# Causal mask of a float32 attention: GpSimd selects in the probabilities in place of bf16 products in the scores, with a new order of side tasks

## Chip, cores and metric

The kernel runs on one core of a Trainium2 chip. The metric is device time in microseconds of one execution; the time before is 1144.42 us, the median of three runs (1140.67 to 1144.87).

## What is computed

A macaron block: half a mixture-of-experts layer, causal attention, half a mixture-of-experts layer again, each behind a layer norm and added to its input. Everything is float32, with 2048 tokens of 128 features. The change is in the attention alone: 16 heads of 64, keys and values by way of a 64-wide latent, rotary positions.

```
scores = einsum('bhsd,bhtd->bhst', q, k) / sqrt(D)
causal = triu(full((S, S), -inf), k=1)
probs  = softmax(scores + causal[None, None], axis=-1)
out    = einsum('bhst,bhtd->bhsd', probs, v)
```

## The kernel before, in words

Each engine has a program of its own, written by hand, and they meet at semaphores. The first mixture-of-experts layer takes the time up to about 134 us, the last one the time from about 1070 us on; between them stands the attention, in eight *pairs* of heads. The programs of the first and the last pair are written out; the six between are one loop with a register.

A pair is four *units*, one for each block b of 512 queries, and unit b has 4b + 4 *steps*, one for each 128 keys i: 40 steps a pair. In a step, for each of the two heads:

- TensorE makes scores with the keys on the partitions, 128 x 512, in PSUM (`scores`, lines 837 to 857): two products that together hold q and k split into high and low parts (line 849, line 851; the second also subtracts each query's shift, its row maximum). The last four steps of a unit (i >= 4b) are diagonal: only the queries from q0 = 128 (i - 4b) on are made, so they are 512, 384, 256 and 128 wide, and a third, bf16 product (line 855) adds -1e30 above the diagonal of the 128 x 128 corner.
- ScalarE takes the exponentials into one of four slots of `probs` (`exps`, line 1121), once the slot's sum and value products of four steps before are done.
- GpSimd adds the slot, both heads at once, to `rowacc` (line 546), step after step; each sum waits for the one before. The first two slots of a unit are added in one instruction.
- TensorE multiplies the slots with the latents (`pv`, lines 820 to 835). It does this for two steps at a time, at odd steps, for the steps i - 3 and i - 2; those of a unit's last two steps come in the next unit's step 1.

Beside the steps stand *tasks*, by a plan written out by hand (`PLAN`, lines 58 to 74): for each step a list before the value products and a list behind them. Every engine walks the same list and does its own part. The tasks are:

- "proj blk kind": TensorE projects q or k of the next unit or pair (line 759), ScalarE makes four turned copies in PSUM (line 1095); "split": VectorE applies the rotary factors and splits into high and low parts (lines 1330 to 1341). SyncE then moves the parts into place with eight DMAs a block (`move_split`, lines 417 to 436); before the queries' DMAs it waits until the scores of unit 3's steps no longer need the old data.
- "max blk tt c": TensorE makes scores of 128 queries with the queries on the partitions, row tiled (line 772, and for the diagonal blocks bf16 mask products at line 778), into one of two PSUM bank pairs, the *duo*, in turn; VectorE takes the row maximum (line 1348). There are 40 a pair. "colmax" and "shift" turn a block's maxima into the shift row (lines 1355, 788, 1103).
- "rowsum": TensorE sums `rowacc` of the unit before over the partitions (line 815), after all of that unit's sums on GpSimd (`acc_done`); VectorE takes reciprocals. "outproj": the output projection of that unit (line 802), which VectorE scales and adds to x (line 1376).
- "weights" and "out_weights": copies of the next pair's weights.

The "max" tasks keep the true row maximum of the masked scores, so they need their own mask, and the change leaves that one as it is.

Of the kernel before, what the change touches and what calls it, by code (L numbers as in the profile page):

```python
# [22 lines left out]
BF16 = mybir.dt.bfloat16  # L23
# [4 lines left out]
P = 128  # L28
# [30 lines left out]

# [1 line left out]

# [3 lines left out]

# [3 lines left out]

# [4 lines left out]
]  # L74
# [133 lines left out]


def accs_until(p, b, i):  # L210

    while i < 0:
        b, i = (b - 1, i + UNIT_STEPS[b - 1]) if b > 0 else (NC - 1, i + UNIT_STEPS[NC - 1])
        p = p - 1 if b == NC - 1 else p
    ops = max(1, ACC_OPS[b][i])
    return p * ACCS + (ACC_START[b] + ops)
# [34 lines left out]
def macaron_kernel(nc, x_in, wq, w_kv_down, w_k_up, w_v_up, wo, controller, f1, bias, f2,  # L251
                   rope_cos, rope_sin, tie, out):
    persistent, ffn_memory, attn_memory = ExitStack(), ExitStack(), ExitStack()
    with persistent:
        def sb(name, shape, dtype=F32, stack=persistent):
            return stack.enter_context(nc.sbuf_tensor(name, shape, dtype))
# [15 lines left out]
        half_causal = sb("half_causal", [P, 2, P], BF16)  # L272
        causalT_bf = sb("causalT_bf", [P, P], BF16)
        ones_col = sb("ones_col", [P, 1])
# [72 lines left out]
        def sem(name):  # L347
# [7 lines left out]

        pool_const, halves_ready, zeroed, blocks_zeroed, hidden_zeroed = map(
            sem, ["pool_const", "halves_ready", "zeroed", "blocks_zeroed", "hidden_zeroed"])
        wprep_mm, wprep_out = sem("wprep_mm"), sem("wprep_out")
# [104 lines left out]
        def _(pool):  # L463
# [3 lines left out]
            nc.gpsimd.memset(causal_bf[:, :], 0.0).then_inc(pool_const, 1)  # L467
            nc.gpsimd.memset(causalT_bf[:, :], 0.0).then_inc(pool_const, 1)
            nc.gpsimd.memset(ones_col[:, :], 1.0).then_inc(pool_const, 1)
            nc.gpsimd.memset(zero_col[:, :], 0.0).then_inc(pool_const, 1)  # L470
            pool.wait_ge(pool_const, 6)
            for m, one in ((ident, 1.0), (ident_bf, 1.0)):
# [3 lines left out]
                                    pattern=[[-1, P]], channel_multiplier=1).then_inc(pool_const, 1)  # L476
            nc.gpsimd.affine_select(out=causalT_bf[:, :], in_=causalT_bf[:, :], compare_op=ALU.is_ge, fill=NEG, base=0,
                                    pattern=[[1, P]], channel_multiplier=-1).then_inc(pool_const, 1)

# [45 lines left out]
            def pair_steps(p, last_pair):  # L525
                for b in range(NC):
                    for i in range(UNIT_STEPS[b]):
# [4 lines left out]
                        slot = probs[:, (UNIT_START[b] + i) % 4, :, :]  # L532
                        pool.wait_ge(exp_done, 2 * (n + 1))
                        acc = rowacc[:, b % 2, :, q0:512]
                        if i == 0:
# [14 lines left out]
            pair_steps(0, False)  # L550
            with pool.Fori(1, PAIRS - 1) as p:
                pair_steps(p, False)
# [7 lines left out]
        def _(pe):  # L560
            pe.wait_ge(pool_const, 10)

# [257 lines left out]
            def pv(p, b, i):  # L820
# [6 lines left out]
                q0 = 128 * max(diag, 0)  # L827
                pe.wait_ge(exp_done, 2 * (n + 1))
                if i == 0:
                    wait(pe, o_ready, 4 * p + b)  # L830
# [6 lines left out]
            def scores(p, b, i):  # L837
# [9 lines left out]
                for h in range(2):  # L847
                    wait(pe, exp_done, 2 * n + h - 1)
                    nc.tensor.matmul(psum[:, h, q0:512], k_twice[:, h, keys], q_split[:, h, cols],  # L849
                                     start=True, stop=False)  # L850
                    done = nc.tensor.matmul(psum[:, h, q0:512], k_ones[:, h, keys],  # L851
                                            q_shift[:, h, cols], start=False, stop=i < 4 * b)
                    if i >= 4 * b:

                        done = nc.tensor.matmul(psum[:, h, q0:q0 + P], ident_bf[:, :],  # L855
                                                causalT_bf[:, :], start=False, stop=True)
                    done.then_inc(scores_ready, 1)
# [85 lines left out]
        def _(act):  # L943
# [75 lines left out]

            act.wait_ge(pool_const, 10)  # L1020
            for half in range(2):
# [445 lines left out]
```

## Time and profile before

| | |
|---|---|
| median of 3 runs | 1144.42 us (1140.67 to 1144.87) |
| the profiled execution | 1137.76 us, span 1135.4 us |
| busy: TensorE, its weight loads | 1029.2 us (91%), 612.5 us (54%) |
| busy: VectorE, ScalarE, GpSimd | 768.4, 613.2, 641.4 us |
| mean granted TensorE clock | 0.956 |
| chain that ended last | TensorE 69%, VectorE 12%, ScalarE 8%, DMA 4% |

The profile shows one execution; times in it count from its first instruction. PE is TensorE's products, PEld its weight loads, DVE is VectorE, ACT ScalarE, POOL GpSimd, SP SyncE; a q behind one of these means the engine's sequencer. A row of the timeline has a start and a length in us, the engine, the line, and what it writes and reads; equal neighbours are merged (x2), and square brackets give the idle time ahead of it and what ended that. The length of a TensorE product is from its start to a modelled end, and lengths of neighbours overlap, so spacing is read from the starts.

### The profile page before, as it was taken

To read this page: it belongs to the slowest core of one execution; us is meant where nothing else is said; L and a number is where in the kernel's file an instruction comes from. 1 tells how busy PE (TensorE), PEld (TensorE's weight loads), DVE (VectorE), ACT (ScalarE), POOL (GpSimd) and SP (SyncE) were. 2 spreads that over 40 slices of the span, in tenths; PEclk is the share of its full clock that TensorE was granted. 3 is DMA by queue.
4 is the path that set the end of the run, shared out by engine and by line. 5 is a ranking of instruction groups with operands and counts; after the bars stand their busy time and mean duration, and the time that the engine had idled before them with its cause. 6 is when DMAs were issued, how large, how long until landed. Compare 5 with 4: busy or idle time off the path is not lost.

```text
span 1135.4 us, 19464 instructions
## 1 busy us (share of the span) xinstructions
PE 1029.2 (91%) x6590; PEld 612.5 (54%) x6590; DVE 768.4 (68%) x1251; ACT 613.2 (54%) x1163; POOL 641.4 (56%) x339
## 2 busy tenths in 40 slices
PE   4696699899989999999999999999999989998868
PEld 3575355555554555455546554655465545653446
DVE  8668677657766676667666766676658675756575
ACT  4755354655475537554665466545644564544644
POOL 4303156675667556846683667466846684575730
PEclk9995599999999999999999999999999999998989
DMA  8023320242024201510150106020512042200311
GB/s 245 2 75 77 90 57 1 56 112 57 1 57 112 55 0 43 123 39 17 25 141 20 35 3 145 20 53 0 141 26 55 0 117 50 56 1 0 106 44 38
DMA packets 40137, 65.19 MB, mean 57 GB/s; under 512 B 6720, under 2 KB 12064, under 8 KB 39840
## 3 DMA queue, kind: packets, MB, share of 16 engines
q1 hardware_dynamic: 40096, 64.64, 22.4%
q8 instruction: 26, 0.43, 0.2%
q14 instruction: 15, 0.12, 0.0%
HBM read 13.24 MB, written 1.05 MB: 13 GB/s over the span
## 4 chain that ended last, share of the span: by engine, by line
PE 69%; DVE 12%; ACT 8%; DMA 4%; issue 4%; SPq 2%; POOL 1%; ACTq 0%; DVEq 0%; POOLq 0%
PE psum L832 18%; PE psum L849 13%; PE psum L772 10%; PE psum L851 9%; ACT psum L1095 5%; DMA k_sides<-parts 4%; PE psum L759 3%; PE psum L815 3%; PE psum L698 2%; PE psum L802 2%; PE psum L788 1%; PE psum L855 1%; DVE row_max L1348 1%; DVE xn L1195 1%; ACT probs L1121 1%
## 5 line engine op out<-in xcount | busy, mean ns | idle before, releaser
L546 POOL TENSOR_TENSOR rowacc<-probs,rowacc 128x1024 f32<-128x1024 f32 (+3 forms) x264 | 522.1, 1978 | 120.2 <-ACT probs L1121 105.8
L1121 ACT ACTIVATE probs<-psum 128x512 f32<-128x512 f32 (+3 forms) x640 | 315.2, 531 | 352.8 <-PE psum L851 195.4
L1348 DVE TENSOR_REDUCE row_max<-psum 128x2 f32<-128x1024 f32 (+3 forms) x320 | 333.1, 1063 | 130.2 <-PE psum L778 70.3
L849 PE MATMUL psum<-q_sides,k_sides 128*128 128x512 f32 (+3 forms) x640 | 276.1, 432 | 13.6 <-ACT probs L1121 12.6
L832 PE MATMUL psum<-probs,latent 128*64 128x512 f32 (+3 forms) x1280 | 276.5, 554 | 0.0
L851 PE MATMUL psum<-q_sides,k_sides 128*128 128x512 f32 (+3 forms) x640 | 237.6, 371 | 0.0
L849 PEld LDWEIGHTS psum<-q_sides,k_sides 128*128 128x128 f32 x640 | 123.2, 193 | 111.4 <-ACT probs L1121 51.3
L546 POOL TENSOR_TENSOR rowacc<-probs 128x1024 f32<-128x1024 f32 x24 | 57.3, 2386 | 192.6 <-ACT probs L1121 192.6
L772 PE MATMUL psum<-k_sides,q_sides 64*128 64x512 f32 (+3 forms) x640 | 140.9, 461 | 26.9 <-DMA k_sides<-parts 16.7
L1095 ACT COPY psum<-psum 32x512 f32<-32x512 f32 x256 | 141.4, 552 | 31.6 <-PE psum L759 24.0
L832 PEld LDWEIGHTS psum<-probs,latent 128*64 128x64 f32 x1280 | 79.4, 139 | 118.6 <-issue 89.3
L851 PEld LDWEIGHTS psum<-q_sides,k_sides 128*128 128x128 f32 x640 | 123.4, 193 | 9.6 <-issue 0.7
L772 PEld LDWEIGHTS psum<-k_sides,q_sides 64*128 64x128 f32 x640 | 59.9, 188 | 114.7 <-issue 69.8
L1330 DVE TENSOR_TENSOR rope_a<-psum,cos_sb 128x512 f32<-128x512 f32 x64 | 45.2, 706 | 103.5 <-ACT psum L1095 102.6
L1376 DVE SCALAR_TENSOR_TENSOR x_sb<-psum,rinv,x_sb 128x128 f32<-128x128 f32 x256 | 72.0, 344 | 27.9 <-PE psum L802 26.0
L815 PEld LDWEIGHTS psum<-ones_col,rowacc 128*128 128x128 f32 x512 | 62.2, 193 | 2.1
L815 PE MATMUL psum<-ones_col,rowacc 128*128 128x1 f32 x512 | 59.8, 247 | 0.0
L855 PE MATMUL psum<-causalT_bf,ident_bf 128*128 128x128 bf16 x256 | 59.1, 231 | 0.0
L1103 ACT ACTIVATE q_sides<-psum 1x512 fp32r<-1x512 f32 x64 | 37.6, 587 | 35.8 <-PE psum L788 34.1
L1335 DVE TENSOR_TENSOR psum<-psum,rope_a 128x512 f32<-128x512 f32 x64 | 44.8, 700 | 7.0 <-DVE psum L1332 0.5
L1339 DVE CAST parts<-psum 128x512 fp32r<-128x512 f32 x64 | 44.3, 692 | 3.4
L546 POOL TENSOR_TENSOR rowacc<-probs,zero_col 128x1024 f32<-128x1024 f32 x8 | 15.1, 1892 | 55.5 <-ACT probs L1121 55.5
(113 smaller groups left out, 959.9 us busy)
## 6 DMA issues: line engine op xcount, KB each, us to landing
q_sides<-parts SPq DMA_DIRECT2D x64, 256.0 KB, 3.6
k_sides<-parts SPq DMA_DIRECT2D x64, 256.0 KB, 3.7
q_sides<-parts SPq DMA_DIRECT2D x64, 128.0 KB, 3.6
k_sides<-parts SPq DMA_DIRECT2D x64, 128.0 KB, 2.9
f_sb<-in_L_ffn_f_dram SPq DMA_DIRECT2D x2, 2048.0 KB, 9.1
x_sb<-in_L_attn_x_dram SPq DMA_DIRECT2D x4, 256.0 KB, 3.5
cos_sb<-in_rope_cos_dram SPq DMA_DIRECT2D x4, 256.0 KB, 4.9
sin_sb<-in_rope_sin_dram SPq DMA_DIRECT2D x4, 256.0 KB, 6.6
```

The costliest lines, as they stand in the source:

```text
L546: nc.gpsimd.tensor_tensor(acc, slot[:, :, q0:512], before, ALU.add).then_inc(acc_done, 1)
L772: last = nc.tensor.matmul(psum[:, bank + 1 - h, 0:n], q_split[rows, h, q0:q0 + P], k_twice[rows, h, 512 * c:512 * c + n], start=True, stop ...
L815: last = nc.tensor.matmul(psum[:, 7, TPC * h + tt:TPC * h + tt + 1], rowacc[:, b % 2, h, P * tt:P * tt + P], ones_col[:, :], start=True, s ...
L832: last = nc.tensor.matmul(psum[64 * h:64 * h + 64, 6, q0:512], latent[:, i, :], probs[:, (UNIT_START[b] + i) % 4, h, q0:512], start=i == 0 ...
L849: nc.tensor.matmul(psum[:, h, q0:512], k_twice[:, h, keys], q_split[:, h, cols], start=True, stop=False)
L851: done = nc.tensor.matmul(psum[:, h, q0:512], k_ones[:, h, keys], q_shift[:, h, cols], start=False, stop=i < 4 * b)
L855: done = nc.tensor.matmul(psum[:, h, q0:q0 + P], ident_bf[:, :], causalT_bf[:, :], start=False, stop=True)
L1095: nc.scalar.copy(psum[to:to + 32, bank + 1, :], psum[of:of + 32, bank, :]).then_inc(turned_ready, 1)
L1121: nc.scalar.activation(probs[:, (UNIT_START[b] + i) % 4, h, q0:512], psum[:, h, q0:512], ACT.Exp, scale=DH ** -0.5).then_inc(exp_done, 1)
L1330: nc.vector.tensor_tensor(rope_a[:, kind, :], straight, cos_sb[:, cols], ALU.mult).then_inc(cos_part, 1)
L1348: nc.vector.reduce_max(row_max[:, :, tt, blk % 2, c:c + 1], psum[:, 2 + 2 * turn:4 + 2 * turn, 0:n], AX_X).then_inc(duo_free[turn], 1)
L1376: added = nc.vector.scalar_tensor_tensor(out=tok, in0=psum[:, 2 + 2 * turn + h, P * tt:P * tt + P], scalar=rinv[:, TPC * h + tt:TPC * h + ...
```

## The change

The third product of a diagonal step and its constant go. GpSimd, once a diagonal slot's exponentials are there, sets the entries above the diagonal of the 128 x 128 corner to zero, in place, one select for each head, waits for both, and then adds the slot as before. The value products of a diagonal step wait for the masks as well. GpSimd's loop over the six middle pairs is unrolled. The plan is a new one: the same tasks, placed at other steps.

```diff
 PLAN = [
-    [("shift 1, max 2 0 2", "max 2 1 0"), ("max 2 0 0", "max 2 2 0"), ("", "max 2 0 1"), ("rowsum", "outproj")],
-    [("proj 3 0", "split 3 0, proj 3 1"), ("rowsum, split 3 1", ""), ("", "max 2 1 1"), ("", "max 2 3 2"),
-     ("max 2 2 2", ""), ("max 2 3 1, max 2 2 1", "max 3 3 3"), ("", "max 2 3 0, out_weights"),
-     ("max 2 1 2", "colmax 2, shift 2, max 3 0 3, outproj")],
-    [("rowsum, max 3 1 1, weights 0", "max 3 0 0"), ("", "max 3 0 1"), ("", "max 3 1 0"),
-     ("max 3 1 2, max 3 0 2", ""), ("max 3 3 2", "outproj"), ("max 3 3 1", "max 3 2 0"), ("max 3 2 1", "max 3 3 0"),
-     ("", "max 3 1 3"), ("max 3 2 3, proj 0 0", ""), ("max 3 2 2", ""), ("colmax 3", "shift 3"), ("", "")],
-    [("proj 0 1", ""), ("split 0 0, split 0 1, rowsum", ""), ("outproj", "proj 1 0"), ("", "split 1 0"),
-     ("proj 1 1, split 1 1", ""), ("", "max 0 0 0"), ("max 0 1 0", "max 0 3 0"), ("proj 2 0", ""), ("", ""),
-     ("split 2 0, proj 2 1, split 2 1", ""), ("max 1 3 0", ""), ("", "max 1 0 0"), ("", "max 0 2 0, max 1 0 1"),
-     ("", "colmax 0, max 1 1 0, max 1 1 1"), ("shift 0, max 1 2 0", ""), ("max 1 2 1", "max 1 3 1, colmax 1")],
+    [("max 2 0 0, shift 1, max 2 3 1", "max 2 0 2"), ("max 2 1 0", ""), ("max 2 2 0", ""), ("rowsum", "outproj")],
+    [("proj 3 0, proj 3 1", ""), ("split 3 0, rowsum", "split 3 1"), ("max 2 2 2", ""), ("", "max 2 3 0, max 2 1 1"),
+     ("out_weights", "max 2 0 1"), ("max 2 2 1", "max 2 1 2, max 2 3 2"), ("", "max 3 3 3, max 3 0 0"),
+     ("", "colmax 2, shift 2, max 3 0 3, outproj, max 3 1 1")],
+    [("weights 0, rowsum", ""), ("max 3 3 2, max 3 3 0", ""), ("max 3 0 1, max 3 3 1", ""), ("", "max 3 0 2"),
+     ("max 3 2 1", "outproj"), ("", "max 3 1 3"), ("", "max 3 2 3"), ("max 3 1 2", "max 3 1 0, max 3 2 2"),
+     ("proj 0 0", ""), ("max 3 2 0, colmax 3", ""), ("shift 3", ""), ("", "")],
+    [("", "proj 0 1, split 0 0, split 0 1"), ("rowsum", ""), ("outproj", ""), ("proj 1 0", "split 1 0"),
+     ("", "proj 1 1"), ("split 1 1", "max 0 0 0"), ("max 0 1 0", "max 0 3 0"), ("proj 2 0, split 2 0", ""), ("", ""),
+     ("proj 2 1", ""), ("", "split 2 1"), ("", "max 1 0 0"), ("max 0 2 0", "max 1 0 1"),
+     ("colmax 0, max 1 1 1, max 1 1 0", ""), ("shift 0, max 1 3 0, max 1 2 0", ""),
+     ("max 1 2 1", "max 1 3 1, colmax 1")],
 ]
...
+def masks_until(p, b, i):
+    return 32 * p + 8 * b + 2 * (i - 4 * b + 1)
@@ -531,6 +532,14 @@
                         pool.wait_ge(exp_done, 2 * (n + 1))
+                        if i >= 4 * b:
+                            for h in range(2):
+                                kept = nc.gpsimd.affine_select(out=slot[:, h, q0:q0 + P], in_=slot[:, h, q0:q0 + P],
+                                                               compare_op=ALU.is_ge, fill=0.0, base=0,
+                                                               pattern=[[1, P]], channel_multiplier=-1)
+                                kept.then_inc(masked, 1)
+                            pool.wait_ge(masked, masks_until(p, b, i))
                         acc = rowacc[:, b % 2, :, q0:512]
...
-            with pool.Fori(1, PAIRS - 1) as p:
+            for p in range(1, PAIRS - 1):
                 pair_steps(p, False)
@@ -826,6 +835,8 @@
                 pe.wait_ge(exp_done, 2 * (n + 1))
+                if diag >= 0:
+                    wait(pe, masked, masks_until(p, b, i))
@@ -849,11 +860,7 @@
                     done = nc.tensor.matmul(psum[:, h, q0:512], k_ones[:, h, keys],
-                                            q_shift[:, h, cols], start=False, stop=i < 4 * b)
-                    if i >= 4 * b:
-                        done = nc.tensor.matmul(psum[:, h, q0:q0 + P], ident_bf[:, :],
-                                                causalT_bf[:, :], start=False, stop=True)
+                                            q_shift[:, h, cols], start=False, stop=True)
                     done.then_inc(scores_ready, 1)
```

Left out are the constant `causalT_bf` (a memset and a select at the start) and the counts of the semaphore that tells of the constants.

## Rows read from the trace of the kernel before

**Rows 1.** The page: busy time, share of the span and instructions of each engine.

```profile
PE 1029.2 (91%) x6590; PEld 612.5 (54%) x6590; DVE 768.4 (68%) x1251; ACT 613.2 (54%) x1163; POOL 641.4 (56%) x339
```

**Rows 2.** Busy time by stretch: us, busy (x) PE, PEld, DVE, ACT, POOL; PEclk, DMA, GB/s.

```profile
367.69:485.00 117.31, 113.00 (x668) 64.97 (x665) 78.83 (x121) 64.53 (x126) 74.19 (x37) 0.97 0.22 54
485.00:599.49 114.49, 110.03 (x668) 63.29 (x664) 78.74 (x121) 64.31 (x126) 74.31 (x37) 1.00 0.23 55
```

**Rows 3.** Timeline of TensorE, a full-width diagonal step: start, length (us), what.

```profile
474.22 0.50 PE L849 MATMUL psum<-q_sides,k_sides 128*128 128x512 f32 x1
...
475.55 0.44 PE L772 MATMUL psum<-k_sides,q_sides 64*128 64x384 f32 x2
```

**Rows 4.** Timeline of TensorE, plain steps and row maxima.

```profile
527.49 0.50 PE L849 MATMUL psum<-q_sides,k_sides 128*128 128x512 f32 x1
...
528.06 0.40 PE L849 MATMUL psum<-q_sides,k_sides 128*128 128x512 f32 x1
528.29 0.40 PE L851 MATMUL psum<-q_sides,k_sides 128*128 128x512 f32 x1
528.62 0.50 PE L772 MATMUL psum<-k_sides,q_sides 64*128 64x512 f32 x2
529.04 0.50 PE L849 MATMUL psum<-q_sides,k_sides 128*128 128x512 f32 x1
...
530.17 0.76 PE L772 MATMUL psum<-k_sides,q_sides 64*128 64x512 f32 x4
530.86 0.65 PE L832 MATMUL psum<-probs,latent 128*64 128x512 f32 x2
```

**Rows 5.** Timeline of TensorE, the 384-wide diagonal step.

```profile
476.26 0.45 PE L849 MATMUL psum<-q_sides,k_sides 128*128 128x384 f32 x1
476.54 0.34 PE L851 MATMUL psum<-q_sides,k_sides 128*128 128x384 f32 x1
476.72 0.23 PE L855 MATMUL psum<-causalT_bf,ident_bf 128*128 128x128 bf16 x1
476.76 0.42 PE L849 MATMUL psum<-q_sides,k_sides 128*128 128x384 f32 x1
...
477.36 0.65 PE L832 MATMUL psum<-probs,latent 128*64 128x512 f32 x2
```

**Rows 6.** One line, L473, and the timeline of GpSimd at the start.

```profile
L473 POOLq MODIFY_POOL_CONFIG  x2: 11/11/11, 1.6 to 1.6; - x2
...
1.68 0.29 POOL L473 TENSOR_SCALAR_AFFINE_SELECT ident<-ident 128x128 f32<-128x128 f32 x1 [0.24 <-POOL zero_col L470]
1.93 0.29 POOL L473 TENSOR_SCALAR_AFFINE_SELECT ident_bf<-ident_bf 128x128 bf16<-128x128 bf16 x1
```

**Rows 7.** Timeline, the end of unit 2.

```profile
549.37 0.87 ACT L1121 ACTIVATE probs<-psum 128x384 f32<-128x384 f32 x2
...
550.40 4.00 POOL L546 TENSOR_TENSOR rowacc<-probs,rowacc 128x768 f32<-128x768 f32 x3 [1.57 <-ACT probs L1121]
...
552.01 1.72 PE L832 MATMUL psum<-probs,latent 128*64 128x512 f32 x8
...
556.31 1.84 PE L815 MATMUL psum<-ones_col,rowacc 128*128 128x1 f32 x16
```

**Rows 8.** One line, L222 (the helper that waits), TensorE's sequencer: ns min/median/max.

```profile
L222 PEldq EVENT_SEMAPHORE  x353: 51/51/2937, 100.7 to 1073.6; - x177
```

**Rows 9.** Timelines of GpSimd and of TensorE, the end of attention.

```profile
1058.98 11.94 POOL L546 TENSOR_TENSOR rowacc<-probs,rowacc 128x1024 f32<-128x1024 f32 x6
...
1070.75 0.87 PE L832 MATMUL psum<-probs,latent 128*64 128x256 f32 x8
```

**Rows 10.** Timeline of TensorE, "shift 1".

```profile
486.76 0.65 PE L788 MATMUL psum<-ident,max_col 128*65 128x128 f32 x4 [0.36 <-DVE max_col L1355]
```

**Rows 11.** Timeline of TensorE, "max 0 0 0" in unit 3.

```profile
572.34 0.33 PE L772 MATMUL psum<-k_sides,q_sides 64*128 64x128 f32 x2 [2.10 <-DMA k_sides<-parts]
```

**Rows 12.** Groups of instructions by shape: the smallest sum on GpSimd.

```profile
L546 POOL TENSOR_TENSOR rowacc<-probs,rowacc 128x256 f32<-128x256 f32 x32 | 23.3, 729 | 4.7 <-ACT probs L1121 2.4
```

More of the change, by code:

```diff
@@ L272, in macaron_kernel @@
         half_causal = sb("half_causal", [P, 2, P], BF16)
-        causalT_bf = sb("causalT_bf", [P, P], BF16)
         ones_col = sb("ones_col", [P, 1])
@@ L354, in macaron_kernel @@
         rope_loaded = [sem(f"rope_loaded{b}") for b in range(NC)]
-        pool_const, halves_ready, zeroed, blocks_zeroed, hidden_zeroed = map(
-            sem, ["pool_const", "halves_ready", "zeroed", "blocks_zeroed", "hidden_zeroed"])
+        pool_const, halves_ready, zeroed, blocks_zeroed, hidden_zeroed, masked = map(
+            sem, ["pool_const", "halves_ready", "zeroed", "blocks_zeroed", "hidden_zeroed", "masked"])
         wprep_mm, wprep_out = sem("wprep_mm"), sem("wprep_out")
@@ L467, in _ @@
             nc.gpsimd.memset(causal_bf[:, :], 0.0).then_inc(pool_const, 1)
-            nc.gpsimd.memset(causalT_bf[:, :], 0.0).then_inc(pool_const, 1)
             nc.gpsimd.memset(ones_col[:, :], 1.0).then_inc(pool_const, 1)
             nc.gpsimd.memset(zero_col[:, :], 0.0).then_inc(pool_const, 1)
-            pool.wait_ge(pool_const, 6)
+            pool.wait_ge(pool_const, 5)
             for m, one in ((ident, 1.0), (ident_bf, 1.0)):
@@ L476, in _ @@
                                     pattern=[[-1, P]], channel_multiplier=1).then_inc(pool_const, 1)
-            nc.gpsimd.affine_select(out=causalT_bf[:, :], in_=causalT_bf[:, :], compare_op=ALU.is_ge, fill=NEG, base=0,
-                                    pattern=[[1, P]], channel_multiplier=-1).then_inc(pool_const, 1)
             for c in range(NC):
@@ L560, in _ @@
         def _(pe):
-            pe.wait_ge(pool_const, 10)
+            pe.wait_ge(pool_const, 8)
             def turn_weights():
@@ L1018, in first_choice @@
                 copy_value_weights(0)
-            act.wait_ge(pool_const, 10)
+            act.wait_ge(pool_const, 8)
             for half in range(2):
```

## The prediction, made before the change was run

> **What bounds the kernel now.** I read the page's busy line first, then busy time by stretch, then single steps in order of time. The busy line [rows 1] has TensorE at 91% of the span and GpSimd at 56%. A busy TensorE need not be a full one, so the stretches are next: from the first scores of one pair of heads to those of the next [rows 2], TensorE is busy 110.0 of 114.5 us at full clock, GpSimd only 74.3. TensorE's program order sets a pair's time; GpSimd has 40 us a pair to give. The kernel has eight such pairs. The two stretches also show the clock: one holds 1.00 and takes 114.49 us, its neighbour has a granted mean of 0.97 and takes 117.31, so time at 1.2 instead of 2.4 GHz costs some 2.8 us in a pair that has it.
>
> **What the 256 mask products cost.** The length that the trace shows for a product is latency, not spacing, so I compare starts. A diagonal step of full width runs from 474.22 to the next work at 475.55, 1.33 us [rows 3]; a plain step, also between two row-maximum tasks, from 527.49 to 528.62, 1.13 us [rows 4]. The two products are worth 0.20 us. The 384-wide diagonal step takes 1.10 (476.26 to 477.36) [rows 5]. Without products I build it from gaps: 0.28 to the second product, 0.18 for each of the next two (as 476.54 to 476.72), and 0.18 plus the 0.10 that the plain step pays at its end (0.33 against 0.23): 0.92, so 0.18 saved. For the 256- and 128-wide steps I take 0.16, an estimate from these. A unit (one query block of one pair) saves 0.20 + 0.18 + 0.16 + 0.16 = 0.70 us, and there are 32 units. I leave out the first (the opening interleaves it with other work) and the last (TensorE waits there for others): 30 x 0.70 = **21.0 us gained**. The ends: 0.04 each, the gap from the mask product to the next head's first product (476.72 to 476.76), gives 10.2; the 0.23 us that the row of the mask product shows gives 59. I stay at 21.0 because it compares whole steps.
>
> **What GpSimd takes on.** A 128x128 f32 select took 0.29 us, and the next started 0.25 behind it [rows 6], so two take 0.54. With a semaphore hop of 0.11 (an estimate: the first select came some 0.24 behind a memset with a wait and a configuration) a diagonal step gets 0.65 us longer on GpSimd, 10.4 us a pair, within the 40. What counts is where somebody waits behind it. The tightest place is the end of unit 2 [rows 7]: its three last sums run from 550.40 for 4.00 us to 554.40, and the row sums, which need the last of them, start on TensorE at 556.31; 1.91 us are spare, and three steps with selects add 1.95. TensorE arrives earlier too: 0.32 by the products of the two last steps, 0.18 and 0.20 by those of the two before, and 0.42 because one maximum task fewer [rows 4] stands ahead of "proj 0 0" in unit 2. But the sums follow the exponentials of 549.37, which queue on ScalarE behind that projection's four copies, so GpSimd's chain gains 0.20 + 0.42 of it. GpSimd ends at 554.40 + 1.95 - 0.62 = 555.73, TensorE arrives at 556.31 - 1.12 = 555.19: a wait of about 0.5 us, in which the row sums and all behind them on TensorE (the value products of the unit's last two steps, then scores) stand still, and so do the exponentials that need those scores. In eight pairs **4.0 us lost**. The value products also wait for the masks. Of those in [rows 7], the second step's start half-way, near 552.9, where its sum started at 550.40, 2.5 us before and so its masks would be done 1.9 before: nothing, and the cover is the lag of two steps at which they are issued. The wait instruction itself costs TensorE at most 0.051 us [rows 8], 128 times, 6.5 us; it passes while earlier products still stream, so I take nothing.
>
> At the end GpSimd has no spare time: its last six sums run back to back from 1058.98 for 11.94 us, and the value products of the last two steps start at 1070.75 [rows 9]. Four steps of 0.65 push the last mask to about 1072.7 (the last sum starts near 1070.2, plus 2.6, less the hop), where the last product would start at 1071.2. With its hop, **1.6 us lost**, on the path: dispatch and the last row sums queue behind.
>
> One page speaks against masks on this engine. The row first: the first select starts at 1.68, right behind two configuration instructions at 1.6, with 0.24 us idle in all, and no row goes from sums back to selects [rows 6]. So a return costs nothing to 0.1 us by the nearest row, three times in unit 2's chain, at most 2.4 us in eight pairs; I take nothing. The Trainium skill (GPSIMD Engine Reference, Instruction dispatch) says that the first call of freshly loaded code pays about 6 us with no visible instruction. No such gap stands ahead of the first select here; by that rule the sum would be the third rival's.
>
> **What the new order does.** The 40 maximum tasks of a pair are placed anew. ScalarE, VectorE and SyncE keep the order of projections, splits and DMAs, so those queues pass nothing. "weights 0" (a ScalarE copy, a VectorE subtraction) now precedes a reciprocal that is wanted four steps later: nothing. A lone maximum takes 0.42 us (528.62 to 529.04), two together 0.69 (530.17 to 530.86) [rows 4], so a joined pair saves 0.15. Counted, the runs of maxima fall from 32 to 29 a pair: 0.45, in seven pairs **3.2 us gained**. "shift 1" stalled TensorE 0.36 us for the column maximum [rows 10]; a maximum now fills that, but the third one of that step needs a bank that VectorE still reads, some 0.3 by estimate: **0.4 gained**. The biggest wait, 2.10 us for the keys' DMA in unit 3 [rows 11], stays: those DMAs may start when the fourth scores of unit 3 have read the old data, and the order from there to "max 0 0 0" is the same. Two constants fewer on GpSimd at the start, and its unrolled loop with more instructions to fetch: nothing, covered by its 40 us a pair and by the loads at the start.
>
> **Sum.** -21.0 - 3.2 - 0.4 + 4.0 + 1.6 = -19.0 us. The profiled execution took 1137.76 (span 1135.4); less 19.0 is 1118.8. The median of the three runs is 1144.42, 6.7 above it; against that I forecast **1125**.
>
> **Rivals.** *GpSimd becomes the bound (slower).* If a select in the stream costs what the smallest sum costs, 0.73 us [rows 12], a diagonal step grows by 1.57 instead of 0.65. Unit 2's wait grows by 3 x 0.92 to 3.3 us, 26 in eight pairs, the one at the end by 3.7 to 5.3: 31 lost against 24.6 gained, 1151, more if other units' row sums wait too. It turns slower past about 0.6 us a select. For it: selects were only seen alone; against it: the select's row, and that it reads one input. 12%.
>
> *The gain reappears as waits.* TensorE arrives earlier at places anchored elsewhere (ScalarE's copies behind projections, VectorE's reads), so only the 10.2 materialise and the order gives nothing: 1144.4 - 10.2 + 5.6 = 1140. For it: the 2.10 us wait; against it: 110.0 of 114.5. 15%.
>
> *Selects reload their code.* 74.3 + 10.4 leaves 30 us a pair to GpSimd, 1.9 for each of 16 returns; past that every microsecond of a return is 16 a pair. At 3 us a return that is some 18 a pair, 144 in all: 1270. By the page's 6 us, an estimate, some 1650. 3%.
>
> *The clock.* If the four pairs that now hold 1.00 fall to 0.97, 4 x 2.8 = 11 us are added: 1136; if none falls, 1114. 6%.
>
> **Numbers.** The forecast's own case has the other 64%. A measurement of this kernel tells about 0.5% from no change, 5.7 us: faster is below 1138.7, slower above 1150.1. Faster: 64 + 6 + a third of the 15, 75%. Same: the rest of that and a little of the first rival, 11%. Slower: 14%. Range: below, no slow clock and no wait at the row sums, 1125 - 11 - 4 = 1110, with the part of GpSimd's end 1108; above, into the first rival, 1148.
>
> **What would show it.** Line 855's group gone; selects at 0.25 to 0.3 us; full-width diagonal steps at 1.13; the wait at unit 2's row sums near 0.5 with GpSimd as releaser; the keys' wait still 2.1; pairs near 112 us. I am wrong if selects take over 0.6, if value products wait for GpSimd, or if pairs stay at 114.5 with new waits where the products were.

## The result, and the profile of the changed kernel

The changed kernel takes 1138.88 us (median of 20 runs, 1133.01 to 1144.15); the kernel before, beside it, 1145.3 (20 runs, 1140.67 to 1152.43). The ratio is 0.9936 [0.9918, 0.9953]: 7.3 us faster by the ratio (6.4 by the medians), where 19 were forecast. Ratios leave out runs more than 1.5% above the quickest of their kernel, which are three of the twelve in experiment 2 and no others. The profiled execution took 1140.09 us, span 1138.4, mean granted clock 0.941; in that of before the clock was 0.956. The median clock of the runs is 0.942 after, and 0.951 in the 51 runs of before beside the experiments. So spans of the two profiles aren't set against each other below; single steps, waits, and units at full clock are.

The page of the changed kernel, busy line, chain by engine, and the select's group (columns as in [rows 1] and [rows 12]):

```profile
PE 1025.8 (90%) x6334; PEld 612.0 (54%) x6334; DVE 767.6 (67%) x1251; ACT 606.6 (53%) x1163; POOL 704.9 (62%) x593
...
PE 71%; DVE 14%; ACT 5%; issue 4%; SPq 3%; DMA 3%; POOL 0%; DVEq 0%; ACTq 0%
...
L538 POOL TENSOR_SCALAR_AFFINE_SELECT probs<-probs 128x128 f32<-128x128 f32 x256 | 69.7, 298 | 65.3 <-ACT probs L1128 65.3
```

The shortest, median and longest select (ns), and who waited for it (us, times), stand in the answer for line 538:

```profile
L538 POOL TENSOR_SCALAR_AFFINE_SELECT probs<-probs x256: 289/295/749, 135.3 to 1071.2; 128x128 f32<-128x128 f32 x128
...
  PEld psum L843: 0.5, 1
```

Against [rows 1], the 256 products are gone and GpSimd is busy 63.5 us longer. Its share of the chain is 0%, VectorE's went from 12% to 14%. The select's median is 0.295 us. One weight load of the value products waited for it, 0.5 us at 841.29, in a middle pair, behind products that still streamed. GpSimd isn't the limit.

The timeline of a pair's first steps, which answers to [rows 3] and [rows 10]:

```profile
714.56 0.50 PE L860 MATMUL psum<-q_sides,k_sides 128*128 128x512 f32 x1
...
714.67 1.23 DVE L1355 TENSOR_REDUCE row_max<-psum 128x2 f32<-128x1024 f32 x1 [0.92 <-PE psum L787]
...
715.68 0.50 PE L781 MATMUL psum<-k_sides,q_sides 64*128 64x512 f32 x2
...
716.32 0.65 PE L797 MATMUL psum<-ident,max_col 128*65 128x128 f32 x4
716.48 0.54 POOL L538 TENSOR_SCALAR_AFFINE_SELECT probs<-probs 128x128 f32<-128x128 f32 x2 [2.55 <-ACT probs L1128]
716.52 2.69 DVE L1355 TENSOR_REDUCE row_max<-psum 128x2 f32<-128x1024 f32 x3 [0.33 <-PE psum L781]
...
717.10 1.89 POOL L555 TENSOR_TENSOR rowacc<-probs,zero_col 128x1024 f32<-128x1024 f32 x1
...
717.89 0.33 PE L781 MATMUL psum<-k_sides,q_sides 64*128 64x128 f32 x2 [0.49 <-DVE row_max L1355]
```

The full-width diagonal step takes 1.12 us (714.56 to 715.68) where it took 1.33. Two selects and their hop take GpSimd 0.62 (716.48 to 717.10). "shift 1" at 716.32 no longer waits. But the third maximum of the step, at 717.89, waits 0.49 us for VectorE, which reads the earlier two one after the other from 716.52 (one read of full width takes 1.23, as at 714.67).

The end of unit 2, which answers to [rows 7], and the keys' wait, to [rows 11]:

```profile
549.14 0.54 POOL L538 TENSOR_SCALAR_AFFINE_SELECT probs<-probs 128x128 f32<-128x128 f32 x2 [0.56 <-ACT probs L1128]
...
554.04 0.74 POOL L555 TENSOR_TENSOR rowacc<-probs,rowacc 128x256 f32<-128x256 f32 x1
...
554.83 1.86 PEld L824 LDWEIGHTS psum<-ones_col,rowacc 128*128 128x128 f32 x16 [0.31 <-POOL rowacc L555]
554.83 1.95 PE L824 MATMUL psum<-ones_col,rowacc 128*128 128x1 f32 x16
...
687.38 0.33 PE L781 MATMUL psum<-k_sides,q_sides 64*128 64x128 f32 x2 [1.72 <-DMA k_sides<-parts]
```

The last sum ends at 554.78 and the row sums start at 554.83, with no idle time of TensorE's products ahead of them. Over the whole run the list of waits has TensorE stand for GpSimd's sums in these weight loads alone, 7 times and 0.3 us each, behind scores that still stream. The keys' wait is 1.72 instead of 2.10.

The end of attention, which answers to [rows 9]: the start of the last row sums before, then the changed kernel.

```profile
1072.58 0.62 PE L815 MATMUL psum<-ones_col,rowacc 128*128 128x1 f32 x5
```

```profile
1071.00 0.54 POOL L538 TENSOR_SCALAR_AFFINE_SELECT probs<-probs 128x128 f32<-128x128 f32 x2
1071.48 0.87 PE L843 MATMUL psum<-probs,latent 128*64 128x256 f32 x8
...
1073.32 1.84 PE L824 MATMUL psum<-ones_col,rowacc 128*128 128x1 f32 x16
```

From the last value products to the row sums it is 1.84 us, against 1.83 before (1070.75 to 1072.58), and the list of waits has no product stand for a mask here: in this execution the masks cost nothing at the end. In the profiles of experiments 5, 7 and 8 value products wait 1.1 us for them in the last pair.

Last, TensorE's waits for VectorE's maxima (engine, line, what it waited for: us in all, times, longest), before and then after. The waits for the row maxima grew by 12.0 us; those for the column maximum (2.5 us) are gone. In the other direction, TensorE's waits for the keys' DMA fell from 16.7 to 12.1 us.

```profile
PE psum L788 <- DVE max_col L1355: 2.5, 7, 0.4
PE psum L772 <- DVE row_max L1348: 2.4, 6, 0.6
```

```profile
PE psum L781 <- DVE row_max L1355: 14.4, 33, 0.7
```

And the clock, in busy time by stretch of the changed kernel (columns as in [rows 2]): a whole pair, then the pieces of a unit 0 in the next:

```profile
482.46:598.56 116.10, 110.95 (x637) 63.99 (x633) 78.21 (x121) 63.26 (x126) 82.27 (x69) 0.97 0.22 54
607.00:608.80 1.80, 1.80 (x15) 1.21 (x16) 0.21 (x1) 0.00 (x0) 1.72 (x4) 1.00 0.00 0
608.80:612.20 3.40, 3.40 (x23) 2.00 (x19) 0.00 (x0) 0.00 (x0) 0.64 (x1) 0.50 0.00 0
```

At 608.80 the granted clock drops to 0.50, that is 1.2 GHz, with TensorE busy 1.80 of the 1.80 us ahead. Just before, it had run 16 one-column products:

```profile
605.98 1.92 PE L824 MATMUL psum<-ones_col,rowacc 128*128 128x1 f32 x16
```

They are the row sums that the plan places in unit 0 (they belong to unit 3 of the pair before). All six middle pairs show a slow stretch behind these row sums in unit 0, three of them another behind unit 2's, which run in unit 3; in the profile of before two of the six have one in unit 0.

### The profile page after: what moved, and what is told of

Read it like the earlier page. It is cut to its first block, busy times and chain, and to the rows that moved or that the text cites. A ratio compares the mean times of both kernels' runs of the same rounds, so it can differ in the third digit from the quotient of the medians.

```text
span 1138.4 us, 19086 instructions
## 1 busy us (share of the span) xinstructions
PE 1025.8 (90%) x6334; PEld 612.0 (54%) x6334; DVE 767.6 (67%) x1251; ACT 606.6 (53%) x1163; POOL 704.9 (62%) x593
## 4 chain that ended last, share of the span: by engine, by line
PE 71%; DVE 14%; ACT 5%; issue 4%; SPq 3%; DMA 3%; POOL 0%; DVEq 0%; ACTq 0%
PE psum L843 19%; PE psum L860 14%; PE psum L862 9%; PE psum L781 9%; DVE row_max L1355 4%; PE psum L824 4%; PE psum L811 3%; PE psum L707 3%; PE psum L768 3%; DMA k_sides<-parts 2%; ACT psum L1102 2%; SPq L435 1%; SPq L440 1%; DVE xn L1202 1%; ACT probs L1128 1%
## 5 line engine op out<-in xcount | busy, mean ns | idle before, releaser
L1128 ACT ACTIVATE probs<-psum 128x512 f32<-128x512 f32 (+3 forms) x640 | 309.0, 531 | 372.3 <-PE psum L862 369.9
L1355 DVE TENSOR_REDUCE row_max<-psum 128x2 f32<-128x1024 f32 (+3 forms) x320 | 329.7, 1061 | 136.7 <-PE psum L781 82.5
L860 PE MATMUL psum<-q_sides,k_sides 128*128 128x512 f32 (+3 forms) x640 | 269.2, 425 | 15.7 <-ACT probs L1128 15.1
L862 PE MATMUL psum<-q_sides,k_sides 128*128 128x512 f32 (+3 forms) x640 | 237.7, 375 | 0.0
L781 PE MATMUL psum<-k_sides,q_sides 64*128 64x512 f32 (+3 forms) x640 | 143.7, 463 | 34.5 <-DVE row_max L1355 14.4
L538 POOL TENSOR_SCALAR_AFFINE_SELECT probs<-probs 128x128 f32<-128x128 f32 x256 | 69.7, 298 | 65.3 <-ACT probs L1128 65.3
L811 PEld LDWEIGHTS psum<-w_out,o_sb 64*128 64x128 f32 x512 | 38.8, 227 | 13.5 <-issue 12.4
```

What stands on the lines that cost most here:

```text
L538: kept = nc.gpsimd.affine_select(out=slot[:, h, q0:q0 + P], in_=slot[:, h, q0:q0 + P], compare_op=ALU.is_ge, fill=0.0, base=0, pattern=[[1 ...
L781: last = nc.tensor.matmul(psum[:, bank + 1 - h, 0:n], q_split[rows, h, q0:q0 + P], k_twice[rows, h, 512 * c:512 * c + n], start=True, stop ...
L811: last = nc.tensor.matmul(psum[:, bank + h, P * tt:P * tt + P], o_sb[rows, (b + 1) % 2, P * tt:P * tt + P], w_out[rows, :], start=True, st ...
L1128: nc.scalar.activation(probs[:, (UNIT_START[b] + i) % 4, h, q0:512], psum[:, h, q0:512], ACT.Exp, scale=DH ** -0.5).then_inc(exp_done, 1)
L1355: nc.vector.reduce_max(row_max[:, :, tt, blk % 2, c:c + 1], psum[:, 2 + 2 * turn:4 + 2 * turn, 0:n], AX_X).then_inc(duo_free[turn], 1)
```

## The experiments

Two theories stood at first. **The order:** selects and removed products do what was forecast, and the new order gives much of it back, by waits or by the clock. **The masks:** the products were worth less than 21 us, or the selects cost it somewhere. Times are medians; "before" was run beside each. A *clean* unit is one of a middle pair in which the clock stays at 1.00, by differences of the first scores' starts in the one profile of each kernel.

**1. The change with the old order.** All four lists are those of the kernel before.

```diff
 PLAN = [
-    [("max 2 0 0, shift 1, max 2 3 1", "max 2 0 2"), ("max 2 1 0", ""), ("max 2 2 0", ""), ("rowsum", "outproj")],
+    [("shift 1, max 2 0 2", "max 2 1 0"), ("max 2 0 0", "max 2 2 0"), ("", "max 2 0 1"), ("rowsum", "outproj")],
...
```

> Selects on GpSimd with the old order of tasks. If the products are worth 0.70 us a unit and the new order is what gave part of it back, pairs without a slow clock take 114.5 - 2.8 + about 0.3 for unit 2's row sums = 112.0 us, and the time is about 18 us below before unless slow-clock stretches are added. If the new order is needed to hide the masks, value products or row sums wait for GpSimd by a microsecond or more a pair, and the time is that of the changed kernel or above it.

Measured: 1131.51 us (1124.14 to 1138.2), before 1144.73, ratio 0.9864 [0.9814, 0.9913]. It beats the changed kernel, though the two intervals miss each other only just. By the medians the new order gives back 7.4 us of what the mask's move gains. A pair at full clock takes 112.04 us (its row stands under experiment 11), as expected.

**2. The new order alone, with the products.** The kernel before with all four new lists.

```diff
 PLAN = [
-    [("shift 1, max 2 0 2", "max 2 1 0"), ("max 2 0 0", "max 2 2 0"), ("", "max 2 0 1"), ("rowsum", "outproj")],
+    [("max 2 0 0, shift 1, max 2 3 1", "max 2 0 2"), ("max 2 1 0", ""), ("max 2 2 0", ""), ("rowsum", "outproj")],
...
```

> Old mask products with the new order. If the order alone loses, units 0 and 1 grow by the waits for VectorE's banks (0.5 in unit 0, twice 0.4 in unit 1) and pairs without a slow clock take 114.5 to 115.5 us: same as before or up to 8 us slower. If the order gains what was forecast (0.5 a pair), 114.0: up to 4 us faster.

Measured: 1150.4 us (median of twelve, 1136.1 to 1157.3), before 1144.73, ratio 1.0007 [0.9969, 1.0045]: no gain from the order. Its waits for VectorE's row maxima are already there, 34 of them:

```profile
PE psum L773 <- DVE row_max L1349: 12.4, 34, 0.7
```

**3. The changed kernel with neither products nor selects**.

```diff
-                        if i >= 4 * b:
-                            for h in range(2):
-                                kept = nc.gpsimd.affine_select(out=slot[:, h, q0:q0 + P], in_=slot[:, h, q0:q0 + P],
...
-                            pool.wait_ge(masked, masks_until(p, b, i))
...
-                if diag >= 0:
-                    wait(pe, masked, masks_until(p, b, i))
```

> The changed kernel without the selects and without the waits for them; the probabilities above the diagonal stay in, so the output is that of no mask on the scores. If GpSimd's masks are hidden but for unit 2's row sums, the pairs are 0.1 to 0.5 us shorter than the changed kernel's at equal clock, 1 to 6 us in all. If the masks are what holds the changed kernel, it falls by 10 us or more.

Measured: 1136.03 us (1130.76 to 1144.63), ratio 0.9923 [0.989, 0.9956]. The forecast's 1125 without the 5.6 us that it put on GpSimd would be 1119.4; 16.6 are missing with no select in the kernel, so the selects aren't where the gain went.

**4. The same with the old order.**

> As the run before, with the old order of tasks: the mask products gone and nothing in their place. The products' full price in this order: 22 us below before if whole steps of 0.70 us a unit come out on the path, at equal clock; about 10 if half reappears as waits. If slow-clock stretches set the rest, the mean granted clock is below 0.95 and the pair holds two of them.

Measured: 1124.06 us (1119.27 to 1130.56), ratio 0.9812 [0.977, 0.9855]. The products are worth 1.88%, 21.5 us. The clean units tell what is order and what is mask (us, units 1, 2, 3 and their sum):

| | 1 | 2 | 3 | sum |
|---|---|---|---|---|
| old order, products (before) | 24.39 | 31.99 | 45.84 | 102.22 |
| old order, selects (1) | 23.73 | 31.41 | 45.15 | 100.29 |
| old order, no mask (4) | 23.74 | 31.40 | 45.20 | 100.34 |
| new order, products (2) | 25.75 | 31.17 | 45.27 | 102.19 |
| new order, selects (after) | 25.22 | 30.79 | 44.91 | 100.92 |
| new order, no mask (3) | 25.21 | 30.79 | 44.76 | 100.76 |

The entries are medians, but unit 3 is clean only once in the changed kernel and in experiment 3, and for experiments 1 and 4 its entry is the shorter of two (the first middle pair takes 45.85 and 45.98).

In the old order the products' going saves 1.93 us in these three units, and the selects cost nothing. In the new order it saves 1.27. Part of the missing 0.66 shows in TensorE's waits: from experiment 2 to the changed kernel those for row maxima rise from 12.4 to 14.4 us in all, those for ScalarE's exponentials from 13.2 to 15.1, together 0.5 a pair. Unit 0 takes 12.28 before, 11.74 in experiment 1 and 12.54 in experiment 2; after is never clean there.

**5. Where the waits are: unit 0's maxima spread out, in the new order.** The maximum at 717.89, the third of step 0, goes to step 1, and the one that stood there to step 2; nothing else moves.

```diff
-    [("max 2 0 0, shift 1, max 2 3 1", "max 2 0 2"), ("max 2 1 0", ""), ("max 2 2 0", ""), ("rowsum", "outproj")],
+    [("max 2 0 0, shift 1, max 2 3 1", ""), ("max 2 0 2", ""), ("max 2 1 0, max 2 2 0", ""), ("rowsum", "outproj")],
```

> The changed kernel with the five maxima of unit 0 spread otherwise: the third one leaves step 0, where TensorE waited 0.5 us for a bank. If that wait is on the path, unit 0 gets 0.4 to 0.5 us shorter and the run 3 to 4 us faster than the changed kernel; if it only moves to the next maximum, no change.

Measured: 1126.88 us (1119.75 to 1135.95), before 1148.52, ratio 0.9826 [0.9775, 0.9878]. Unit 0 falls to 11.23 us clean, against 12.54 less the 0.54 that the products gave in the old order, 12.0: 0.8 a pair, 6 us in eight. With the slow clock in it the difference is the same: in the fourth middle pair unit 0 takes 13.54 in the changed kernel and 12.72 here, with 3.3 and 3.2 us at 1.2 GHz. A whole clean pair takes 112.13, as in the old order (112.04). The waits fall by 3.9 us:

```profile
PE psum L781 <- DVE row_max L1355: 10.5, 23, 1.0
```

By the ratios it gained 1.1%, some 12 us, over three times what was expected; experiment 8 bears on what of that is the clock.

**6, 7. The clock: row sums of 32 columns in place of one**, in the old order with selects and in the changed kernel. Each total stands 32 times in a bank that held 8 columns; VectorE reads every 32nd. The weights loaded are the same.

```diff
-        ones_col = sb("ones_col", [P, 1])
+        ones_col = sb("ones_col", [P, 32])
...
-                        last = nc.tensor.matmul(psum[:, 7, TPC * h + tt:TPC * h + tt + 1],
+                        last = nc.tensor.matmul(psum[:, 7, 32 * (TPC * h + tt):32 * (TPC * h + tt) + 32],
...
-                    nc.vector.reciprocal(rinv[:, :], psum[:, 7, 0:8]).then_inc(rinv_ready, 1)
+                    nc.vector.reciprocal(rinv[:, :], psum[:, 7, 0:256:32]).then_inc(rinv_ready, 1)
```

> Selects, old order of tasks, and each of the row sums' one-column products made 32 columns wide (32 equal columns; VectorE reads the first of each). If the stretches at half clock come from the row sums, the granted mean rises over 0.95, pairs stay near 112.0 us throughout, and the time falls 5 to 12 us below the run with the old order and narrow sums. If they come from elsewhere, clock and time stay within 3 us of that run, or get worse by the columns' own time (up to 0.5 us a row sum, 16 us in all).

> The changed kernel with the same wide row sums. If the clock is what separates the two orders, it comes down to the wide run with the old order. If the order's own waits are worth 0.84 us a pair, it stays about 7 us above that run, though it falls by the two slow stretches of each pair, some 3 us a pair, 20 us at most.

Measured: 1127.12 us in the old order, ratio 0.9822 [0.9778, 0.9866], and 1128.56 in the new, 0.9829 [0.9788, 0.987]; before 1148.52 for both. The median clock of the runs is 0.9535 in either, against 0.945 (experiment 1) and 0.942 (after). In the changed kernel the stretches behind the row sums in unit 0 fall from six in six middle pairs to two, those behind unit 2's from three to none. Four kernels were profiled with either width and nothing else changed (before, experiment 1, the changed kernel and experiment 5 against experiments 10, 6, 7 and 8): 15 of their 24 middle pairs have such a stretch in unit 0 with one column, 2 of 24 with 32. So the narrow products bring the slow clock on there. In the changed kernel the edit gained about 1%; in the old order 0.4%, within the noise.

The two orders now lie 1.4 us apart, where the second expectation has 7 if the order's own waits are worth 0.84 a pair. That doesn't clear the order, because the edit has a price of its own, and a higher one in the old order: the keys' wait grows from 2.04 to 2.45 us there, a second one of 0.5 follows, and clean unit 3 grows from 45.15 to 45.84, but only from 44.91 to 45.16 in the new. A clean pair of the new order with wide sums, against 112.85 of the old:

```profile
597.09:710.33 113.24, 107.76 (x636) 61.80 (x632) 78.26 (x121) 63.13 (x126) 82.30 (x69) 1.00 0.24 56
```

So 0.4 a pair, some 3 us, is left of the difference between the orders.

**8. Both edits together.** Wide sums and spread maxima.

> The changed kernel with both edits that each gained alone: row sums 32 columns wide, and the maxima of unit 0 spread out. Theory one: the two act on different things (the clock behind the row sums, the waits for VectorE in unit 0), so unit 0 is 0.85 us shorter than in the kernel with wide sums alone (clean 11.2 us), eight pairs 6.8 us: about 1122 us, ratio about 0.977. Theory two: most of what the spread order gained was the clock as well, which the wide sums already give back: about 1127 to 1129, as with wide sums alone.

Measured: 1120.31 us (1115.7 to 1120.7), before 1144.72, ratio 0.978 [0.9754, 0.9805]. Against the changed kernel with wide sums alone that is 0.5%, some 5.6 us by the ratios (their intervals overlap): nearer to 6.8 than to nothing. The time alone can't tell it from the clock, whose median also rose, from 0.9535 to 0.959; the clean pairs can: 112.47 us here against 113.24, unit 0 11.25 against 12.07. So the spread order's own worth is about 6 us in eight pairs. The rest of experiment 5, another 6, would then be clock (its median is 0.946 against 0.942 after); that is argued, not shown.

**9. TensorE kept at work in the keys' wait.** What is left of slow clock in the middle pairs of experiment 8 stands behind the keys' wait: it starts 85.4 and 86.0 us into two pairs, and the wait lasts from 83.3 to 85.4. The kernel is that of experiment 8, and:

```diff
+                    if at[0] == 3 and t[1:] == (0, 0, 0):
+                        bank = own_duo(at, p)
+                        for k in range(7):
+                            nc.tensor.matmul(psum[:, bank, :], w_hi[:, 0, :], xT_hi[:, 0:512], start=True, stop=True)
                     pe.wait_ge(qk_ready[blk], 16 * QK_DMAS * (pair + 1))
...
```

> As the kernel with wide sums and spread maxima, and TensorE makes seven products of 512 columns, which nobody reads, in the 1.7 us of unit 3 in which it waits for the keys' DMA. Theory one: the granted clock falls behind that wait, some 87 us into a pair, because TensorE stood still there; with the products it does not, and 7 pairs gain 1.3 to 1.6 us each, 9 to 11 us against the same kernel without them, with a mean granted clock over 0.96. Theory two: the clock falls there for another reason, or the products hold up the keys' tasks: the same time within 3 us, or more.

Measured: 1117.18 us (1115.64 to 1122.03), ratio 0.9781 [0.9758, 0.9805]. By time it can't be told from experiment 8, as theory two has it. The traces lean the other way. Two pairs of experiment 8, then two of this one, by stretch:

```profile
363.49:475.96 112.47, 107.42 (x636) 61.68 (x632) 78.12 (x121) 63.03 (x126) 82.36 (x69) 1.00 0.25 56
475.96:591.45 115.49, 110.46 (x637) 63.58 (x633) 78.24 (x121) 63.24 (x126) 82.31 (x69) 0.97 0.24 55
```

```profile
475.21:587.73 112.52, 109.31 (x643) 62.89 (x639) 78.14 (x121) 63.01 (x126) 82.34 (x69) 1.00 0.25 56
587.73:700.19 112.46, 109.23 (x644) 62.88 (x640) 78.14 (x121) 63.05 (x126) 82.37 (x69) 1.00 0.25 56
```

With the extra products 0.3 us of the wait are left and all six middle pairs of the profile hold 1.00; without them two of six don't, though all six have the wait. Only those two had something to gain, so the 9 to 11 us were too much to expect, and whether the remaining 3 us are real stays open.

**10. Wide sums in the kernel before.** The three edits of experiments 6 and 7, and nothing else.

> The kernel before with the row sums' products 32 columns wide and nothing else. Theory one: the slow clock behind row sums belongs to any kernel here, the one before too, which shows about one such stretch a pair: 3 to 9 us less than the kernel before, ratio 0.992 to 0.997. Theory two: it is what the change brought on, by leaving TensorE less to do at those places: the kernel before stays as it is, ratio 0.998 to 1.002.

Measured: 1148.49 us (1145.24 to 1156.24), ratio 1.0048 [1.0025, 1.007]: slower, which neither theory had. The clock did rise (median 0.9545 against 0.951), but unit 3 takes 46.63 us clean instead of 45.84: the keys' wait grows from 2.10 to 2.5 and a second one of 0.5 follows. A pair at full clock shows it, against 114.49 in [rows 2]:

```profile
608.83:724.22 115.39, 110.16 (x669) 63.33 (x665) 78.74 (x121) 64.29 (x126) 74.22 (x37) 1.00 0.24 55
```

Why the keys land later wasn't found. So wide sums are no gain by themselves; they pay where row sums bring the clock down often.

**11. How near GpSimd is to the limit: every select made twice**, in the old order, with a wait between the two rounds.

```diff
+                            for h in range(2):
+                                kept = nc.gpsimd.affine_select(out=slot[:, h, q0:q0 + P], in_=slot[:, h, q0:q0 + P],
...
+                                kept.then_inc(masked, 1)
+                            pool.wait_ge(masked, masks_until(p, b, i) - 2)
...
```

> Selects and old order, with both selects of a step made twice (the second pair changes nothing). A diagonal step costs GpSimd another 0.65 us. If GpSimd's masks have slack, pairs without slow clock grow only by the wait at unit 2's row sums, by 1.0 to 2.0 us, and value products still wait for nothing. If GpSimd bounds the kernel, pairs grow by the 10.4 us that it gets in addition.

Measured: 1198.7 us (1189.85 to 1203.93), before 1148.52, ratio 1.0444 [1.0393, 1.0496]. TensorE's row sums now wait for GpSimd, two a pair and the longest 2.1 us, and the granted clock of the profile is 0.901:

```profile
PE psum L829 <- POOL rowacc L560: 21.1, 16, 2.1
```

So the rival "GpSimd becomes the bound" isn't far off. GpSimd still doesn't bound the pair, which would have cost 10.4 us in each: the sixteen waits make 21 us in all, about what the products gave (21.5), and a third of the loss against experiment 1 (67 us). The median clock fell from 0.945 to 0.9035, and by the rows below that is some 41 us, an estimate. Why two more waits a pair bring the clock down so far wasn't found. One pair program, that of experiment 1, shows the clock's price, a pair at 1.00 and a pair at 0.93 by stretch:

```profile
358.63:470.67 112.04, 107.56 (x637) 61.90 (x633) 78.43 (x121) 63.24 (x126) 82.44 (x70) 1.00 0.23 56
...
584.16:703.56 119.40, 115.01 (x636) 65.55 (x632) 78.72 (x121) 63.77 (x126) 82.33 (x70) 0.93 0.22 53
```

## Why the prediction was wrong, and what of it held

The direction held and the time lies in the range, but only 7.3 us of 19 came. Two steps failed: the new order, forecast to gain 3.6 us, cost about 7, and the clock, left as it was, fell. That the 5.6 us put on GpSimd didn't come was luck for the number: without it the miss would be larger still. By the terms of the sum:

- **Products, -21.0: right.** The four diagonal steps are shorter by 0.20, 0.20, 0.18 and 0.10 us (medians), 0.68 a unit for 0.70. In the old order the whole removal is worth 21.5 us by experiment 4 (16.6 to 26.3 by its interval). Comparing whole steps was the right choice between 10.2 and 59.
- **The new order, -3.2 and -0.4: wrong, and the first step that failed.** It counted joined maxima by what TensorE saves in a joined run, and not what VectorE needs behind them: a full-width reduction takes 1.23 us where TensorE makes the maximum in 0.26 to 0.42, and there are two bank pairs. A third maximum close behind two others stands until a pair is read, as in the row at 717.89. Even the wait that it did see there, 0.3 by estimate, measured 0.49, and others of 0.4 to 0.6 (26, 34 and 113 us into a pair) were put at nothing. With products the order costs 0.23 us a clean pair (unit 0 +0.26, the others -0.03, in which the keys' wait fell to about 1.75, where 2.1 was forecast to stay). With selects units 1 to 3 alone cost 0.63, and unit 0, by 12.0 against 11.74, another 0.3: about 0.9 us a pair, 7 in eight, where -3.6 was forecast. Pairs near 112 us came with the old order (112.04) and with the maxima spread out (112.13).
- **The clock, taken as unchanged: wrong, and the second step that failed.** It was a rival at 6%, told as pairs falling from 1.00 to 0.97, and that is what happened: no middle pair of the changed kernel's profile holds 1.00. The median clock of the runs fell from 0.951 to 0.942. As an estimate from the rows of experiment 11 (7.36 us for a fall of 0.07 over 119.40 us), a fall of 0.009 over 1138 us costs 9 us; a straight line through the 20 runs of the changed kernel, time against clock, gives 7.
- **Row sums of unit 2, +4.0: nothing.** TensorE's products don't stand there. GpSimd takes 5.64 us from the first select (549.14) to the end of the last sum, 0.3 less than the 4.00 + 1.95 of the working; the hop was 0.08 and not 0.11. **End of attention, +1.6: nothing** in the changed kernel's profile, 1.1 in three others.

Put together: -21.5 for the products, +7 for the order and +7 to 9 for the clock make -5.5 to -7.5, against -7.3 [-9.4, -5.4]. The sum closes, but the order's term rests on clean units of single profiles, and the clock's is an estimate.

**The rivals.** GpSimd's bound didn't come. Its turning point of 0.6 us a select was too high: with two selects of 0.295 in place of one, experiment 11 is 4.4% slower than before. By GpSimd's waits alone, 21 us against 21.5, it would have been about right; the clock came on top. The reloading of code didn't come: sums start 0.083 us behind the second select in the median of 128 steps, 0.085 at most. The Trainium skill (GPSIMD Engine Reference, Instruction dispatch) puts 6 us on the first call of freshly loaded code; no trace here shows that gap in 128 returns. The rival that named 1140, "the gain reappears as waits", came nearest in time and half in mechanism: VectorE's reads are one of the places that it named, but the products were worth their 21 us and not 10.2. The clock's 1136 was near as well, with half of the cause.

What stays open: why this order and the products' going bring the clock down together. By the medians neither does it alone: 0.951 with the order alone (experiment 2) and 0.952 with the removal alone (4), but 0.942 and 0.9425 with both, with selects or without (after and 3). Experiment 1, with 0.945, lies between, and single runs of one kernel lie 0.01 and more apart.

## What to carry to other kernels

Work moved off the bounding engine is worth what whole steps differ by; read that from like steps, and it holds. Before tasks on that engine are joined into longer runs, check the time that their reader needs for each and the buffers between, because a faster producer only meets the same reader earlier. And compare kernels by stretches at one granted clock, then ask separately what the new schedule does to the clock: here it took about as much as the schedule itself.

## What the runs showed of the hardware

- The granted clock fell to 1.2 GHz with TensorE busy all the time: behind 16 products of one column, each with a 128 x 128 weight load. With one column in them 15 of 24 middle pairs have such a stretch in unit 0, with 32 columns and nothing else changed 2 of 24. The Trainium skill (TensorE: Matmul & The Clock Gate, The HAM clock gate) has the chip gate the clock by how busy the engine has been. The trace agrees in part: slow stretches stand behind the keys' wait of 2.1 us (two in experiment 8, none in experiment 9), but no idle time of TensorE's products stands in the 1.80 us ahead of the one shown at 608.80.
- One pair program, in one execution, takes 112.04 us at a mean granted clock of 1.00 and 119.40 at 0.93.
- A select of 128 x 128 f32 on GpSimd that alternates with sums costs what it costs by itself: 0.295 us, two in 0.54.
